# Degree sums moved into the middle of a message-passing MLP, the next pass's operand made beside it, and a residual loaded in place

### Which function is being tuned?

```python
edge_index = stack([src, dst])
h = relu(layernorm(x))                                   # layer 0: one MLP per node
agg = segment_sum(h[src], dst)
a = ((1 + eps) * h + agg) @ W1 + b1                      # 128 -> 512
x = x + gelu(layernorm(a) * ln_g + ln_b) @ W2 + b2       # 512 -> 128
h = relu(layernorm(x))                                   # layer 1: three GCN passes
deg = segment_sum(ones, dst_with_self_loops); dinv = rsqrt(max(deg, 1))
gcn(h, W, b) = segment_sum((h @ W)[src] * dinv[src] * dinv[dst], dst) + b
x = x + gcn(relu(gcn(relu(gcn(h, W1, b1)), W2, b2)), W3, b3)
x = x + attention_layer(relu(layernorm(x)))              # layer 2: two attention rounds
x = x + gcn(relu(gcn(relu(layernorm(x)), U1, c1)), U2, c2)   # layer 3: two GCN passes
```

### What was edited?

- The degree sums go between MLP steps 21 to 45 (of 75) in place of the last 25; they are copied to SBUF after gelu 15, transposed at step 51, and taken to dinv by VectorE at g = 20 and by GpSimd in five pieces after that.
- ScalarE makes the high parts of pass 1's first two blocks after gelus 20 and 22, the other three after the last gelu. VectorE ends the layer norm of blocks 0 to 3 and makes the low parts of blocks 0 to 2 inside the loop.
- In passes 1 and 4 the low part is no longer scaled by 2048: one VectorE instruction makes it (two before), both parts are summed in one PSUM bank, and one copy takes the sum out (two instructions before).
- x of blocks 2 to 4 is loaded straight into G, where the MLP's result also goes, x of block 1 into the place of the aggregates of block 0, and x of block 0 earlier. The stores of A (`save`) are queued one after the other behind these loads, and the stores of x after them.
- TensorE waits ahead of pass 1 for the self loops and the degrees, no longer for layer 1's weights.

```diff
@@ -39,6 +39,13 @@
 PAIR_ROWS = 50
 MLP_LAG = 4
 AGG_LAST = 8
+DEG_STEP = 21
+DEG_AT = 20
+DEG_GELU = 15
+DGT_STEP = 51
+ENDED_AT = (23, 24, 26, 27)
+LOW_AT = (25, 26, 28)
+SPLIT_AT = {20: 0, 22: 1}
 GROUP = 4
 HOTS = 12
 WIDE_HOTS = 8
...
@@ -216,7 +224,8 @@
     rowsum = carve(2 * TILES).rearrange("p (c t) -> p c t", c=2)
     GONE = -(-cut[0] * 2 // NPAD)
     HT = arena[:, BUILD_AT:BUILD_AT + NPAD]
-    deg_rows = parts_flat.bitcast(F32)[:, 0:1024].rearrange("p (r n) -> p r n", r=2)
+    deg_rows = work[:, :, 0:512]
+    x_next = agg_all[:, 0:BW].rearrange("p (t f) -> p t f", t=BT)
     H = parts_flat.bitcast(F32)[:, 0:NPAD].rearrange("p (t f) -> p t f", t=TILES)
 
     psum = ctx.enter_context(nc.psum_tensor("psum", [P, 8, 512], F32))
...
@@ -480,19 +491,20 @@
             sp.wait_ge(s_xn, (m + 1) * BT + 1)
             sp.dma_start(x1v[:, blk(m), :], G[:, blk(m), :]).then_inc(s_x1, 16)
 
-        for m in range(BLOCKS - 1):
-            sp.wait_ge(s_xn, m * BT + 1)
-            sp.dma_start(xnew[:, :, :], xin_v[:, m * BT:(m + 1) * BT, :]).then_inc(s_xb, 32)
-            save(m)
-            if m == 0:
-                sp.wait_ge(s_ast[1], 16 * 2)
-                load_aggregate(EARLY_BLOCKS - 1).then_inc(s_al3, 16)
+        sp.wait_ge(s_ast[1], 16 * 2)
+        load_aggregate(EARLY_BLOCKS - 1).then_inc(s_al3, 16)
+        sp.wait_ge(s_hp, BT)
+        sp.dma_start(x_next, xin_v[:, BT:2 * BT, :]).then_inc(s_xb[1], 16)
+        save(0)
+        sp.wait_ge(s_pad, 1)
+        for c in range(2, BLOCKS):
+            e = min((c + 1) * BT, TILES - 1)
+            sp.dma_start(G[:, c * BT:e, :], xin_v[:, c * BT:e, :]).then_inc(s_xb[2], 16)
+        sp.dma_start(G[0:LAST, TILES - 1, :], t["x"][(TILES - 1) * P:N, :]).then_inc(s_xb[2], 16)
+        for c in range(1, BLOCKS):
+            save(c)
+        for m in range(BLOCKS):
             x1_out(m)
-        sp.wait_ge(s_xn, (BLOCKS - 1) * BT + 1)
-        sp.dma_start(xnew[:, 0:BT - 1, :], xin_v[:, (BLOCKS - 1) * BT:, :]).then_inc(s_xb, 16)
-        sp.dma_start(xnew[0:LAST, BT - 1, :], t["x"][(TILES - 1) * P:N, :]).then_inc(s_xb, 16)
-        save(BLOCKS - 1)
-        x1_out(BLOCKS - 1)
 
         sp.wait_ge(s_hb, TILES)
         sp.wait_ge(s_xbb, BLOCKS)
...
@@ -612,9 +624,12 @@
             hidden_powers(g)
             if g > BT and (g - 3) % BT == 0:
                 norm_power(1, (g - 3) // BT - 1)
-
-        pool.wait_ge(s_dg, 3)
-        pool.tensor_tensor(dinv, dinv, half_neg[:, 0:1].broadcast_to([P, TILES]), ALU.pow).then_inc(s_dinv, 1)
+            if g >= DEG_AT:
+                pool.wait_ge(s_dg, 3)
+                c = g - DEG_AT
+                pool.tensor_tensor(dinv[:, blk(c)], dinv[:, blk(c)], half_neg[:, 0:1].broadcast_to([P, BT]), ALU.pow)\
+                    .then_inc(s_dinv, 1)
+
         norm_power(1, BLOCKS - 1)
         pool.wait_ge(s_w, 16 * 12)
         pool.tensor_scalar(w_pos, wmat[:, 0:2, :], 0.0, None, ALU.max).then_inc(s_pos, 1)
...
@@ -682,27 +697,25 @@
         def flat(v):
             return v.rearrange("p t f -> p (t f)")
 
-        def split(p, nb):
-
-            for c in range(BLOCKS):
-                n = BLOCKS * p + c
-                act.wait_ge(s_sh, BLOCKS * nb + c + 1)
-                if c >= 2:
-                    act.wait_ge(s_r1, n - 1)
-                    act.wait_ge(s_hi, n - 1)
-                for q in range(BT):
-                    tt = c * BT + q
-                    last = act.activation(work[:, c % 2, q * D:(q + 1) * D], G[:, tt, :], ACT.Relu,
-                                          bias=shift[:, tt:tt + 1], scale=rstd[:, tt:tt + 1])
-                last.then_inc(s_h, 1)
-                act.wait_ge(s_h, BLOCKS * nb + c + 1)
-                act.activation(part_block(p, c, 0), work[:, c % 2, :], ACT.Copy, scale=LN_SCALE).then_inc(s_hi, 1)
+        def split(p, nb, c):
+
+            n = BLOCKS * p + c
+            act.wait_ge(s_sh, BLOCKS * nb + c + 1)
+            if c >= 2:
+                act.wait_ge(s_parts, n - 1)
+            for q in range(BT):
+                tt = c * BT + q
+                last = act.activation(work[:, c % 2, q * D:(q + 1) * D], G[:, tt, :], ACT.Relu,
+                                      bias=shift[:, tt:tt + 1], scale=rstd[:, tt:tt + 1])
+            last.then_inc(s_h, 1)
+            act.wait_ge(s_h, BLOCKS * nb + c + 1)
+            act.activation(part_block(p, c, 0), work[:, c % 2, :], ACT.Copy, scale=LN_SCALE).then_inc(s_hi, 1)
 
         def resplit(p, s):
 
             act.wait_ge(s_scale, s)
             for c in range(BLOCKS):
-                n = BLOCKS * p + c + 1
+                n = BLOCKS * (p if p < 4 else p - 1) + c + 1
                 act.wait_ge(s_g, BLOCKS * (p - 2) + c + 1 + 1)
                 act.activation(part_block(p, c, 0), rest[:, 1, :], ACT.Copy, scale=scale_of(p)).then_inc(s_hi, 1)
                 act.wait_ge(s_r1, n)
...
@@ -728,12 +741,18 @@
         act.wait_ge(s_ast[1], 16 * 2)
         for g in range(TILES):
             gelu(g)
+            if g == DEG_GELU:
+                act.wait_ge(s_dgr, 1)
+                act.wait_ge(s_xn, BT + 1)
+                act.activation(deg_rows, psum[:, 0:2, :], ACT.Copy).then_inc(s_dgs, 1)
+            if g in SPLIT_AT:
+                act.wait_ge(s_dgt, 1)
+                act.wait_ge(s_xn, 2 * BT + 1)
+                act.wait_ge(s_hp, (SPLIT_AT[g] + 1) * BT)
+                split(1, 1, SPLIT_AT[g])
         act.wait_ge(s_hp, TILES)
-        act.wait_ge(s_dgr, 1)
-        act.activation(deg_rows, psum[:, 0:2, :], ACT.Copy).then_inc(s_dgs, 1)
-
-        act.wait_ge(s_agg, 2 * BLOCKS)
-        split(1, 1)
+        for c in range(len(SPLIT_AT), BLOCKS):
+            split(1, 1, c)
         resplit(2, 1)
         resplit(3, 1)
 
...
@@ -881,9 +901,11 @@
                     for tt in group:
                         for k in range(PARTS):
 
-                            last = pe.matmul(psum[:, 2 * k + h, 0:HALF], parts_of(p)[:, tt // BT, k, tt % BT, :],
-                                             A[:, tt, ds(c * BW + h * HALF, HALF)], start=(tt == 0),
-                                             stop=(tt == TILES - 1))
+                            bank = h if p in NORMAL else 2 * k + h
+                            start = tt == 0 and (k == 0 or p not in NORMAL)
+                            stop = tt == TILES - 1 and (k == PARTS - 1 or p not in NORMAL)
+                            last = pe.matmul(psum[:, bank, 0:HALF], parts_of(p)[:, tt // BT, k, tt % BT, :],
+                                             A[:, tt, ds(c * BW + h * HALF, HALF)], start=start, stop=stop)
                     if group is last_steps:
                         last.then_inc(s_agg, 1)
                 if after:
...
@@ -947,18 +969,17 @@
                 mlp(*MLP_STEPS[tt - MLP_LAG])
         for n in range(TILES - MLP_LAG, len(MLP_STEPS)):
             mlp(*MLP_STEPS[n])
-            tt = n + TILES - len(MLP_STEPS)
+            tt = n - DEG_STEP
             if tt == 0:
                 pe.wait_ge(s_aggT, 2 * BLOCKS + 2)
-            if tt >= 0:
+            if 0 <= tt < TILES:
                 degrees(tt)
-        pe.wait_ge(s_aggT, 2 * BLOCKS + 2)
-        pe.wait_ge(s_dgs, 1)
-        pe.wait_ge(s_hb, TILES)
-        for b in range(2):
-            for j in range(4):
-                last = pe.transpose(psum[:, 4 + b, j * P:(j + 1) * P], deg_rows[:, b, j * P:(j + 1) * P], ident)
-        last.then_inc(s_dgt, 1)
+            if n == DGT_STEP:
+                pe.wait_ge(s_dgs, 1)
+                for b in range(2):
+                    for j in range(4):
+                        last = pe.transpose(psum[:, b, j * P:(j + 1) * P], deg_rows[:, b, j * P:(j + 1) * P], ident)
+                last.then_inc(s_dgt, 1)
 
         def weigh(p, l, c):
             pe.wait_ge(s_aggT, (BLOCKS * p + c) * 2 + 4)
...
@@ -985,8 +1006,8 @@
             with pe.Fori(1, BLOCKS) as c:
                 aggregate(p, c, lambda tt: weigh(p, l, c - 1) if tt == Y_AT else None)
 
-        pe.wait_ge(s_w, 16 * 12)
         pe.wait_ge(s_self, 2)
+        pe.wait_ge(s_dg, 3)
         gcn(1, 0, lambda: column_sums(1, 2))
         gcn(2, 1, lambda: weigh(1, 0, BLOCKS - 1))
         gcn(3, 2, lambda: weigh(2, 1, BLOCKS - 1))
...
@@ -1343,26 +1364,19 @@
         dve.wait_ge(s_acc, BUILT)
         aggregated(EARLY_BLOCKS - 1, stage[(EARLY_BLOCKS - 1) % 2], stage[(EARLY_BLOCKS - 1) % 2], 6)
 
-        def split(p, nb, degree):
-
-            for step in range(BLOCKS + 2):
-                if 1 <= step <= BLOCKS:
-                    norm_end(nb, step - 1, degree)
-                c = step - 1
-                if c >= 1:
-                    n = BLOCKS * p + c
-                    dve.wait_ge(s_hi, n)
-                    if c >= 3:
-
-                        dve.wait_ge(s_parts, n - 2)
-                    dve.scalar_tensor_tensor(out=rest[:, (c - 1) % 2, :], in0=work[:, (c - 1) % 2, :], scalar=LN_SCALE,
```

(76 more changed lines are left out.)

### What did one profiled run look like?

The page is one execution under the profiler, slowest core; times in us unless marked ns, Lnnn a source line. Parts: engine busy times, 40 slices in busy tenths (PEclk is TensorE's granted clock), DMA queues, the critical chain, the costliest instruction groups (busy, mean ns, idle before and its releaser), DMA issues.

```text
span 1433.6 us, 20602 instructions
## 1 busy us (share of the span) xinstructions
PE 1253.1 (87%) x5884; PEld 712.4 (50%) x5884; DVE 974.2 (68%) x3064; ACT 519.3 (36%) x935; POOL 64.2 (4%) x68
## 2 busy tenths in 40 slices
PE   3777787797859999995999999989999999749997
PEld 1223233365437777773545545445554544427775
DVE  8999888867643333343888888858888888743332
ACT  7566676643341011003433333344333334430100
POOL 2000000002120000002000000000000000030000
PEclk9978879899979999996999999999999999979999
DMA  6000000046520000106233333340343430960011
GB/s 180 1 1 1 10 1 10 10 185 233 217 102 0 0 1 0 47 0 137 44 68 81 80 81 80 73 88 17 65 80 80 81 87 1 404 233 0 0 37 36
DMA packets 194884, 102.31 MB, mean 71 GB/s; under 512 B 161671, under 2 KB 186478, under 8 KB 194798
## 3 DMA queue, kind: packets, MB, share of 16 engines
q1 hardware_dynamic: 194798, 101.36, 25.4%
HBM read 30.44 MB, written 26.67 MB: 40 GB/s over the span
## 4 chain that ended last, share of the span: by engine, by line
PE 73%; DVE 16%; issue 5%; DVEq 3%; ACT 2%; DMA 1%; POOL 0%; SPq 0%; ACTq 0%
PE psum L884 24%; PE psum L1037 19%; PE psum L1047 18%; DVE adjacency L1267 5%; DVE arena L1240 4%; PE psum L967 2%; PE psum L852 2%; PE psum L834 2%; PE psum L927 1%; DVEq L1267 1%; DVEq L1256 1%; PE psum L1018 1%; DVE arena L1235 1%; DMA arena<-in_x 1%; PE psum L915 1%
## 5 line engine op out<-in xcount | busy, mean ns | idle before, releaser
L884 PE MATMUL psum<-adjacency,arena 128*128 (+1 forms) x2500 | 352.3, 301 | 34.5 <-issue 20.4
L884 PEld LDWEIGHTS psum<-adjacency,arena 128*128 128x128 f16 x2500 | 243.0, 98 | 138.0 <-issue 44.9
L1037 PE MATMUL psum<-arena 128*128 (+1 forms) x700 | 307.1, 541 | 1.4 <-ACT arena L761 1.4
L1047 PE MATMUL psum<-adjacency,arena 128*128 128x448 f32 x700 | 300.2, 538 | 3.4 <-DVE adjacency L1566 3.4
L1566 DVE CUSTOM_DVE_ANT_0 adjacency<-adjacency 128x448 f32<-128x448 f32 x350 | 213.6, 622 | 19.6 <-PE psum L1037 9.1
L1559 DVE CUSTOM_DVE_ANT_0 adjacency<-adjacency,psum 128x448 f32<-128x448 f16 x350 | 214.7, 616 | 9.4 <-PE psum L1037 5.7
L852 PE MATMUL psum<-arena 125*128 125x500 f16 x400 | 157.7, 453 | 68.9 <-DVE arena L1240 66.7
L776 ACT ACTIVATE adjacency<-adjacency,arena 128x448 f32<-128x448 f32 x350 | 197.3, 654 | 44.5 <-DVE arena L1583 44.5
L1047 PEld LDWEIGHTS psum<-adjacency,arena 128*128 128x128 f32 x700 | 132.2, 189 | 133.6 <-issue 112.5
L658 ACT ACTIVATE arena<-psum 128x500 f16<-128x500 f32 x276 | 158.7, 587 | 93.3 <-PE psum L852 54.6
L1037 PEld LDWEIGHTS psum<-arena 128*128 128x128 f32 x700 | 129.0, 189 | 123.0 <-issue 108.3
(11 more groups left out here) (180 smaller groups left out, 844.3 us busy)
## 6 DMA issues: line engine op xcount, KB each, us to landing
adjacency_by_src<-adjacency SPq DMA_DIRECT2D x5, 4000.0 KB, 13.6
adjacency<-adjacency_by_src SPq DMA_DIRECT2D x2, 8800.0 KB, 25.6
adjacency<-adjacency SPq DMA_DIRECT2D x1, 4000.0 KB, 17.5
x_after_l<-arena SPq DMA_DIRECT2D x10, 320.0 KB, 5.0
arena<-x_after_l SPq DMA_DIRECT2D x10, 320.0 KB, 3.5
arena<-in_x SPq DMA_DIRECT2D x8, 320.0 KB
adjacency<-adjacency_by_src SPq DMA_DIRECT2D x1, 2400.0 KB, 10.1
early_aggregates<-arena SPq DMA_DIRECT2D x4, 320.0 KB, 2.4
```

Source lines behind the costliest of these rows:

```text
L884: last = pe.matmul(psum[:, 2 * k + h, 0:HALF], parts_of(p)[:, tt // BT, k, tt % BT, :], A[:, tt, ds(c * BW + h * HALF, HALF)], start=(tt = ...
L1037: pe.matmul(psum[:, j % SBANKS, 0:SW], HT[:, j * P:(j + 1) * P], HT[:, ds(c * SW, SW)], start=True, stop=True).then_inc(s_s, 1)
L1047: pe.matmul(psum[:, 5 + b, 0:SW], H[:, j, :], Z[b][:, j, :], start=(j == 0), stop=(j == TILES - 1))\
```

### How fast was the old version?

| what | value |
|---|---|
| time, median of 3 (range) | 1438.12 us (1435.12 to 1439.0) |
| profiled execution: its own time / its span | 1435.45 us / 1433.6 us |
| TensorE matmul busy | 1253.1 us, 87% |
| VectorE / ScalarE / GpSimd busy | 974.2 us, 68% / 519.3 us, 36% / 64.2 us, 4% |
| aggregation matmuls of passes 1 to 5 (L884) | 2500, 352.3 us busy; idle before them 34.5 us |
| gelu (L719) | 100 of 457 ns, four to a tile |
| store of A to HBM | 5 transfers of 4000 KB, 13.6 us each |

### What was predicted before the run?

The MLP was taken as bound by a VectorE, TensorE and ScalarE loop, then a serial tail; from pass 1 on, by TensorE. Sum: -6.5 - 3 + 1 + 4 - 0.5 = -5 us, giving 1433 us, range 1426 to 1440.

### What happened to the run time?

Run time went down by 0.79%.

The changed kernel takes 1425.76 us (median of 4, 1425.04 to 1426.82), the kernel before 1436.97 us (median of 4, 1435.12 to 1439.0); the ratio is 0.9921, 95% interval 0.9907 to 0.9936. The changed kernel's profiled execution took 1425.04 us with a span of 1423.2 us, 10.4 us less than before.

The account below looks back on a forecast made before the run.

Parts of the forecast that it names:

- the sign: Whole kernel: faster by over 0.3% at a chance of 0.56, within 0.3% at 0.31, slower at 0.13.
- Tail: Between last MLP output and pass 1: without the degree chain 7.5 to 8 us remain, about 6.5 us come back.
- Loads: Residual x loads in the MLP loop: VectorE was really idle for them for only 3.8 us; 3 us gained.
- Degrees in the middle: Degree sums in the MLP loop: 16 us of matmuls only moved, meeting a full TensorE there; 1 us added.
- Work put into the loop: MLP loop: high splits, norm ends, low parts, copy and transposes of the degrees moved in; 4 us expected to show.
- the shorter evacuation of passes 1 and 4 is hidden behind its matmuls: Passes 1 and 4: TensorE sets the time, so taking sums out of PSUM faster was given no gain.
- the 0.5 forecast: Start of pass 4: perhaps 0.5 us earlier, with one instruction less.
- The way to the other side: MLP loop and self loops: inserted work wholly on the chain, about 9 us, A's stores some 3 us more; about 1443 us.

### Why the prediction had the sign and not the size

Forecast were 1433 us, 1426 to 1440, as the sum of -5 us of effects on the 1438.12 us known then; measured were 1425.76 us against 1436.97 us, 11.2 us less and just below the range. In this section "the loop" runs from the first bias add of the MLP to the last x add, and "the gap" from there to the first aggregation matmul of pass 1.

**The main cause.** The degree chain left the serial stretch between the MLP and pass 1. That stretch was 14.16 us from the last x add to the first aggregation matmul and is 7.15 us now. With the degrees and the parts of pass 1 put back behind the loop in the changed kernel, it is 13.64 us; with the parts alone put back it is 6.58 us. So the move of the degrees takes 7.1 us out of the gap, pays 2.7 us for it in the loop, and lets pass 1 start 4.4 us sooner. The two kernels took 1432.12 and 1426.3 us, a difference of 5.8 us, or 4.9 us when each is taken against the kernel before on its own chip. The second cause is nearly as large: the residual's loads, alone on the kernel before, shorten the loop by 4.0 us and give 1431.8 us against 1436.7 us. The third is the single PSUM bank for the high and low sums, with 0.28 us in each of the ten blocks of passes 1 and 4. Against them, with the parts of pass 1 in the loop, pass 1 starts 2.4 us later than with them behind it.

**Tail: right in size.** The forecast of 7.5 to 8 us from the last output to pass 1, 6.5 us gained, stands against 7.15 and 7.0 us. Of what it named as serial, the last layer norm (with a power of 1.68 us), one low part of 0.82 us and the self loops of 2.0 us are on the chain; the high parts of the blocks 2 to 4 are not, as ScalarE makes them meanwhile.

**Loads: right in kind, a little small.** VectorE's idle time (3.8 us) was the right reading, and the chain's 4 to 5 us for each load was not, since VectorE did the layer norm of the block before in the same time. Counted at 3 us, measured at 3.97 us in the loop and 4.9 us in all.

**Degrees in the middle: too cheap.** Counted at +1 us, they make the loop 2.7 us longer (102.55 us against 99.88 with the degrees at its end). Of this 1.6 us have come up by the x add of tile 20; the other 1.1 us come behind it, where the granted clock is 0.50 to 0.69 from 396 to 408 us and an output product takes 1.64 to 1.72 us, against a clock of 1.00 and 1.10 us with the degree sums there.

**Work put into the loop: too dear.** Counted at +4 us; moving the norm ends, two high splits and three low parts into the loop lengthens it by 1.8 us (102.55 to 104.33). The stronger surprise is that nothing comes back in the gap: with all of it behind the loop, and the self loops ahead of the low parts, pass 1 starts 2.4 us sooner. The five relus of a high split take 2.04 us, not 2.4: 25 of them had 10.1 us of busy time, and 0.48 us is the length of one, which overlaps the next. The errors of these two terms cancel by luck, 1.7 us one way and 2.2 us the other: the loop's sum, +2 us forecast (-3 + 1 + 4), came out at +1.4 us.

**The step that failed: "the shorter evacuation of passes 1 and 4 is hidden behind its matmuls".** It was not. With high and low sums in banks of their own, the exit took two instructions of 0.49 us for each half, and TensorE's weight loads for the next block started 0.13 us after the second ended. A block took 14.98 us, and with one copy it takes 14.70 us; with two banks alone put back in the changed kernel the period is 14.98 us again and the time 1428.93 us, 3.2 us more. The chain of the kernel before showed it: 100 matmuls at 0.136 us and a weight product of 1.11 us make 14.69 us, not 14.98, and 0.11 us of waiting stands ahead of the last 28 matmuls of each block. The wait sits where TensorE meets the next block: it needs both halves taken out, and only eight matmuls, 1.09 us, cover a half whose two instructions take 1.01 us plus the signals. In all, 2.8 us for the ten blocks were put at nothing. Of the totals only 1425.76 and 1428.93 us show them: with nothing but the single bank and the unscaled low part put into the kernel before, its blocks took 14.70 us too, but the total was 1436.2 us against 1436.7 us, with an interval of -3.0 to +0.9 us.

The Trainium skill (TensorE: Matmul & The Clock Gate, Back-to-back issue gap) gives N/2.4 + 2.5 ns at the full clock as the gap of a matmul by itself, by which I estimate 135.8 ns for 320 columns, and says that at large N this over-counts for a stream in which each matmul has a weight load. Here such a stream ran 72 matmuls in 9.78 us, 135.8 ns each: the formula held, and no over-count shows.

**A term that was missing: the clock at the start of pass 1.** The first 28 matmuls took 6.77 us before and 5.32 us after. The granted clock was 0.51 from 422 to 428 us before; after, it was 0.74 from 416 to 422 us. The shorter gap is not the whole reason: in the three other kernels with gaps of 13.6 to 14.2 us the same 28 took 5.63, 5.98 and 6.27 us, and in those with gaps of 6.6 to 7.2 us 5.30 to 5.51 us. The means of the two groups lie 0.8 us apart, so perhaps that much of the 1.45 goes with the gap. With one profile of each kernel this isn't shown: at the start of pass 4, after some 17 to 20 us without a matmul, the same 28 took 5.58 us before and 5.89 us after. The Trainium skill (TensorE: Matmul & The Clock Gate, Part 1) says that the number of slow matmuls at a start varies from run to run with the phase of the monitor; the four kernels with nearly one gap agree, with 5.63 to 6.77 us.

**The sum of the two profiles.** +1.3 us in the loop, -7.0 in the gap, -1.45 for the first 28 matmuls, -0.28 for each of pass 1's five blocks, make -8.5 us at the end of pass 3; 0.8 us more are gained by the start of pass 4, where 0.5 was forecast, and 1.1 us by the end of it. That is -10.4 us, against a forecast of -5. Of the 5.4 us between them, 2.8 are the exits, 1.1 the clock at the two starts (1.45 less 0.3 lost at pass 4), 0.6 the loop, 0.5 the gap, and 0.3 lie ahead of pass 4, where the 0.5 forecast is found between the return of the matrix and the first matmul (8.96 us before, 8.44 after).

**The way to the other side: neither half came.** The inserted work was to lie wholly on the loop's chain and the stores of A to hold up the self loops. The work showed at 1.8 us, and the self loops start at 414.31 us, as soon as VectorE ends the low part ahead of them; they wait for no store. The prediction's own terms (9 us in place of 4, and 3 us more) make about 1441 us, not the 1443 it gave.

### What carries over to other kernels?

Between two stages, list what is strictly serial and ask which of it depends on data that was complete long before: the degrees needed only the adjacency matrix, and cost 7.1 us in the gap for standing last, of which 4.4 us came back after what their place in the middle costs. Work that is moved forward for company's sake is another matter: the parts of pass 1, which behind the loop run beside the self loops, gained nothing inside it. And before an evacuation is called hidden, multiply the matmuls of a block out at their own rate; what is left over of the period is the wait.

### What did the runs show of the hardware that was not expected?

**The clock did not come back in a loop that was thinned out.** In the changed kernel TensorE stood idle for 3.53 us, from 392.89 to 396.42 us, while VectorE and ScalarE did a layer norm and a high split. After it TensorE had one transpose and one output product per tile, and from 396 to 408 us the granted clock was 0.50, the 1.2 GHz level; the eight matmuls of an output took 1.7 to 2.1 us. The kernel before had an idle stretch as long (3.58 us, to 396.40 us) and the degree sums among the same steps: its clock was 0.68 and 0.75 in the next two stretches of 3 us and 1.00 from 402 us on. With the x loads in place and the degree sums still at the end, the idle stretch was 1.30 us, the clock was 1.00 from 396 to 402 us, and the eight took 1.10 us. So the degree sums were partly paid for by the clock that they kept up.

**GpSimd can stretch a series of VectorE that it meets.** The seven scalings at the end of the attention took 2.64 us before and 5.24 us after (timeline of the changed kernel):

```profile
1232.46 5.23 DVE L1660 TENSOR_SCALAR adjacency<-adjacency,arena 128x448 f32<-128x448 f32 x7
1234.60 2.84 POOL L654 TENSOR_TENSOR adjacency<-adjacency,arena 128x1408 f16<-128x1408 f16 x1 [566.03 <-DMA adjacency<-adjacency_by_src]
```

and before:

```profile
1241.27 2.63 DVE L1636 TENSOR_SCALAR adjacency<-adjacency,arena 128x448 f32<-128x448 f32 x7
1243.54 3.06 POOL L639 TENSOR_TENSOR adjacency<-adjacency,arena 128x1408 f16<-128x1408 f16 x1 [565.74 <-DMA adjacency<-adjacency_by_src]
```

GpSimd's add began 2.14 us after the series in one and 2.27 us in the other. In the changed kernel the series ended 0.25 us after GpSimd's add did; before, it ended 0.36 us into it. The Trainium skill (SBUF — State Buffer, Who interferes with whom) has the two engines share a pair of ports that one holds for a whole instruction while the other stands still, in VectorE's two-port modes; the rows agree with that, with 2.6 us lost to an add of 2.84 us. In the seven profiles the series took 5.2 us in the four where the add began 0.16 to 2.14 us into it, and 2.6 us in the three where it began 2.15 us in or later. By an estimate from seven equal parts of 2.63 us, the last scaling starts 2.25 us in. It cost nothing in the end: pass 4 waits for the matrix to be reloaded, and started 9.3 us earlier all the same.
